# A spectral mixing kernel: the first complex layer in five passes of 128 rows instead of six of 96

## The edit

The six passes of the first layer have three with the imaginary part: high x high, high x rest of the weights, rest x high. The imaginary rest (96 rows) is now cut into three thirds of 32 rows, and three transfers put them below the 96 rows of the other operands (`high` real, `high` imaginary, `rest` real), with the matching rows of weights below theirs; its own pass goes. Since row 96 of `high` is no longer free for the bias, GpSimd makes a second copy of the real high part (`real_high`) with two rows of ones, and the bias goes with the pass of the weights' rest. The imaginary part's transform uses a table with turned sines (`fi`), so that `combine` is one subtraction and one addition over both parts. The next image is loaded one piece per chunk for 12 chunks instead of two per chunk for six.

```diff
+            def pack(n, k):
+                sp.wait_ge(imag_ready, n * NCH + k + 1)
+                cols = slice(0, len(CHUNKS[k]) * P)
+                for i, to in enumerate((high[k % 2][C:P, 0, cols], high[k % 2][C:P, 1, cols], rest[k % 2][C:P, cols])):
+                    sp.dma_start(to, imag_rest[k % 2][i * THIRD:(i + 1) * THIRD, cols]).then_inc(packed[k % 2], 16)
...
             def loads_at(k):
-            return range(max(2 * k - 1, 0), min(2 * k + 1, LOADS))
+            return range(k, min(k + 1, LOADS))
...
                 for k in range(NCH):
                     repeat_t2(n, k)
+                    if k + 2 < NCH:
+                        pack(n, k + 2)
...
+                if n or k >= 2:
+                    pool.wait_ge(packed[k % 2], packed_count(n, k) - 48)
                 pool.wait_ge(x_high, n * NCH + k + 1)
-                for part in range(2):
-                    last = nc.gpsimd.tensor_tensor(rest[k % 2][:, part, 0:m * P], ..., ALU.subtract)
-                last.then_inc(x_rest, 1)
+                nc.gpsimd.tensor_tensor(imag_rest[k % 2][:, 0:m * P], imag, high[k % 2][0:C, 1, 0:m * P],
+                                        ALU.subtract).then_inc(imag_ready, 1)
+                nc.gpsimd.tensor_copy(real_high[k % 2][0:C, 0:m * P], real)
+                nc.gpsimd.tensor_tensor(rest[k % 2][0:C, 0:m * P], real, high[k % 2][0:C, 0, 0:m * P],
+                                        ALU.subtract).then_inc(x_rest, 1)
...
-                terms = [(w1_high, slice(0, C + 1), 0, hi), (w1_rest, slice(0, C + 1), 0, hi),
-                         (w1_high, slice(0, C), 1, hi), (w1_rest, slice(0, C), 1, hi),
-                         (w1_high, slice(0, C), 0, lo), (w1_high, slice(0, C), 1, lo)]
+                terms = [(w1_rest[0:C, 1, :], hi[0:C, 1, :]), (w1_rest[:, 0, :], real_high[k % 2][:]),
+                         (w1_high[:, 0, :], hi[:, 0, :]), (w1_high[:, 1, :], hi[:, 1, :]), (w1_high[:, 2, :], lo[:])]
+                for q, (w, v) in enumerate(terms):
+                    if q == 2:
+                        pe.wait_ge(packed[k % 2], packed_count(n, k))
...
-                nc.vector.tensor_tensor(i[:, :, NCOS:P], i[:, :, 1:HALF], sin_re, ALU.subtract)
-                nc.vector.tensor_tensor(i[:, :, 1:HALF], i[:, :, 1:HALF], sin_re, ALU.add)
-                nc.vector.tensor_tensor(r[:, :, NCOS:P], r[:, :, 1:HALF], sin_im, ALU.add)
-                nc.vector.tensor_tensor(r[:, :, 1:HALF], r[:, :, 1:HALF], sin_im, ALU.subtract).then_inc(combined, 1)
+                nc.vector.tensor_tensor(both[:, :, :, NCOS:P], both[:, :, :, 1:HALF], sines, ALU.subtract)
+                nc.vector.tensor_tensor(both[:, :, :, 1:HALF], both[:, :, :, 1:HALF], sines,
+                                        ALU.add).then_inc(combined, 1)
```

More of the change, by code:

```diff
@@ L48, in fourier_mixer_kernel @@
     SLOT = 2 * P
+    THIRD = C // 3
+    assert C + THIRD == P
     SECOND = 2
@@ L65, in fourier_mixer_kernel @@
     SPLIT = 2.0 ** 11
-    WEIGHTS = 7
-    TABLES = 13
-    FILLS = 26
+    WEIGHTS = 8
+    TABLES = 16
+    FILLS = 30
     def reciprocal_bits(power):
@@ L84, in fourier_mixer_kernel @@
         xs = [sb(f"xs{i}", [C, 2, CK, P]) for i in range(2)]
-        high = [sb(f"high{i}", [C + 1, 2, CK * P], F16) for i in range(2)]
-        rest = [sb(f"rest{i}", [C, 2, CK * P], F16) for i in range(2)]
+        high = [sb(f"high{i}", [P, 2, CK * P], F16) for i in range(2)]
+        rest = [sb(f"rest{i}", [P, CK * P], F16) for i in range(2)]
+        imag_rest = [sb(f"imag_rest{i}", [C, CK * P], F16) for i in range(2)]
+        real_high = [sb(f"real_high{i}", [C + 2, CK * P], F16) for i in range(2)]
         t1_high = [sb(f"t1_high{i}", [P, CK * P], F16) for i in range(2)]
@@ L99, in fourier_mixer_kernel @@
                     .rearrange("p (c h) -> p c h", c=GC) for i in range(UB)]
-        w1_high = sb("w1_high", [C + 1, 2, 2 * C], F16)
-        w1_rest = sb("w1_rest", [C + 1, 2, 2 * C], F16)
-        b1_row = sb("b1_row", [C + 1, 2 * C])
+        w1_high = sb("w1_high", [P, 3, 2 * C], F16)
+        w1_rest = sb("w1_rest", [C + 2, 2, 2 * C], F16)
+        b1_rows = sb("b1_rows", [C + 2, 2 * C])
+        b1_half = sb("b1_half", [C + 2, 2 * C], F16)
+        b1_second = sb("b1_second", [C + 2, 2 * C])
         w2_t1_high = sb("w2_t1_high", [P, 2 * C], F16)
@@ L109, in fourier_mixer_kernel @@
         fx_scaled = sb("fx_scaled", [P, P])
+        fx_turned = sb("fx_turned", [P, P])
         tables = {name: sb(name, [P, P], F16) for name in
-                  ("fh_high", "fh_rest", "fh_low", "gh_high", "gh_rest", "gh_low",
+                  ("fh_high", "fh_rest", "fh_low", "fi_high", "fi_rest", "fi_low", "gh_high", "gh_rest", "gh_low",
                    "ge_high", "ge_rest", "ge_low", "go_high", "go_rest", "go_low")}
         fh = [tables[f"fh_{part}"] for part in ("high", "rest", "low")]
+        fi = [tables[f"fi_{part}"] for part in ("high", "rest", "low")]
         gh = [tables[f"gh_{part}"] for part in ("high", "rest", "low")]
@@ L120, in fourier_mixer_kernel @@
         sums = sb("sums", [P, LOADS])
-        magnitude = sb("magnitude", [P, CL * H])
+        magnitude = sb("magnitude", [P, CL * H], BF16)
         b2_rows = sb("b2_rows", [P, 2 * C])
@@ L124, in fourier_mixer_kernel @@
         b2_back = sb("b2_back", [P, 2 * C])
-        b_masks = sb("b_masks", [P, 2])
-        single = sb("single", [P, 18])
+        b_masks = sb("b_masks", [P, 4])
+        single = sb("single", [P, 19])
         def column(i, n=1):
@@ L134, in fourier_mixer_kernel @@
         back_of = column(11)
[L135 to L140, removed]
+        of_scale = column(12, 6)
+        scaled = [sb(f"scaled{i}", [P, 8]) for i in range(2)]
+        scale, lam, minus_lam, b2_by, b2_high_by, y_scale, b1_by = ([t[:, i:i + 1] for t in scaled] for i in range(7))
+        by_scale = [t[:, 1:7] for t in scaled]
+        back = [t[:, 7:8] for t in scaled]
+        first_row, sign_of_half = b_masks[:, 2:3], b_masks[:, 3:4]
+        minus_back = column(18)
         b_bounds = sb("b_bounds", [P, 2])
@@ L184, in fourier_mixer_kernel @@
         fx_ready = sem("fx_ready")
+        fx_turned_ready = sem("fx_turned_ready")
         b1_ready = sem("b1_ready")
@@ L199, in fourier_mixer_kernel @@
         x_rest = sem("x_rest")
+        imag_ready = sem("imag_ready")
+        packed = [sem(f"packed{i}") for i in range(2)]
         c_done = sem("c_done")
@@ L314, in twice_count, with packed_count @@
             return 32 * (n * repeated(NCH - 1 - (NCH - 1 - k) % 2) + repeated(k))
+        def packed_count(n, k):
+            of_image = (NCH + 1 - k % 2) // 2
+            return 16 * 3 * (n * of_image + k // 2 + 1)
         def at_once_count(n, k):
@@ L381, in _ @@
             for dst, src in ((mir[:], mirror), (fh[0][:], f_h_high), (fh[1][:], f_h_rest), (fh[2][:], f_h_low),
+                             (fi[0][:], f_i_high), (fi[1][:], f_i_rest), (fi[2][:], f_i_low),
                              (gh[0][:], g_h_high), (gh[1][:], g_h_rest), (gh[2][:], g_h_low),
@@ L387, in _ @@
                 load_ring(i)
+            pack(0, 0)
+            pack(0, 1)
             for n in range(IMAGES):
@@ L405, in _ @@
                     i = n * GROUPS + g
+                    if GROUPS - 3 <= g < GROUPS - 1:
+                        pack(n + 1, g - GROUPS + 3)
                     store_ring(i)
@@ L422, in _ @@
             fills += [(t[:], 0.0) for t in w2_t2_bias]
-            fills += [(t[C:C + 1, 0, :], 1.0) for t in high]
+            fills += [(t[C:C + 2, :], 1.0) for t in real_high]
+            fills += [(first_row, 0.0), (sign_of_half, -1.0)]
+            fills += [(b_masks[C:C + 1, 3:4], 1.0)]
             for t in t2_rest:
@@ L429, in _ @@
                               (t[row + 32:row + 33, cols], 2.0 ** BIAS_POWER / SPLIT)]
-            fills += [(w1_rest[C:C + 1, 0, :], 0.0), (w1_high[C:C + 1, 0, :], 0.0)]
+            fills += [(w1_rest[C:C + 2, 0, :], 0.0), (b_masks[C:C + 2, 2:3], 1.0), (b_masks[C:C + 1, 2:3], 0.0)]
             assert len(fills) == FILLS
@@ L445, in split_x @@
                                           xs[k % 2][:, :, 0:m, :].rearrange("c r k m -> c r (k m)")).then_inc(x_high, 1)
+                if n or k >= 2:
+                    pool.wait_ge(packed[k % 2], packed_count(n, k) - 48)
                 pool.wait_ge(x_high, n * NCH + k + 1)
-                m = len(CHUNKS[k])
-                for part in range(2):
-                    last = nc.gpsimd.tensor_tensor(rest[k % 2][:, part, 0:m * P],
-                                                   xs[k % 2][:, part, 0:m, :].rearrange("c k m -> c (k m)"),
-                                                   high[k % 2][0:C, part, 0:m * P], ALU.subtract)
-                last.then_inc(x_rest, 1)
+                real, imag = (xs[k % 2][:, part, 0:m, :].rearrange("c k m -> c (k m)") for part in range(2))
```

(72 more changed lines are left out.)

4 lines of the change are left out of this document (2 added, 2 removed).

## What the kernel has to compute

```python
xs = jnp.fft.rfft2(xf32, axes=(1, 2))
...
o1r = jax.nn.relu(jnp.einsum('bxyhi,hio->bxyho', xr, w1[0]) - jnp.einsum('bxyhi,hio->bxyho', xi, w1[1]) + b1[0])
o1i = jax.nn.relu(jnp.einsum('bxyhi,hio->bxyho', xi, w1[0]) + jnp.einsum('bxyhi,hio->bxyho', xr, w1[1]) + b1[1])
o2r = jnp.einsum('bxyho,hoi->bxyhi', o1r, w2[0]) - jnp.einsum('bxyho,hoi->bxyhi', o1i, w2[1]) + b2[0]
o2i = jnp.einsum('bxyho,hoi->bxyhi', o1i, w2[0]) + jnp.einsum('bxyho,hoi->bxyhi', o1r, w2[1]) + b2[1]
...
out = jnp.fft.irfft2(softshrink(zr) + 1j * softshrink(zi), s=(H, W), axes=(1, 2)) + bias
```

## Baseline

| what | us or share |
|---|---|
| time, median of 3 (lowest to highest) | 604.86 (604.46 to 605.53) |
| the profiled execution's own time | 606.86 |
| its span on the slowest core (all: 594.7 to 605.0) | 605.0 |
| TensorE busy | 577.5 (95%) |
| VectorE busy | 523.4 (87%) |
| ScalarE busy | 447.4 (74%) |
| GpSimd busy | 340.8 (56%) |
| chain that ended last: TensorE | 78% |
| of it, second layer L603 | 16% |
| of it, first layer, `t1` L566 and `t2` L559 | 13% and 7% |
| small transfers that repeat `t2_high` (32 KB), issue to landing | 1.9 |
| loads of the next image into `xt` (512 KB), issue to landing | 6.4 |

### One profiled run, no edit

How to read it: one execution, slowest core, us unless ns; L and a number is a source line. 1 busy time by engine, 2 the same in 40 slices (tenths; PEclk the granted TensorE clock), 3 DMA queues, 4 the chain that set the end, 5 groups by cost and what they waited for, 6 DMA issues and landing times.

```text
span 605.0 us, 16465 instructions; the slowest of 8 cores (594.7 to 605.0 us)
## 1 busy us (share of the span) xinstructions
PE 577.5 (95%) x6474; PEld 497.2 (82%) x6474; DVE 523.4 (87%) x1132; ACT 447.4 (74%) x828; POOL 340.8 (56%) x416
## 2 busy tenths in 40 slices
PE   6989999999999999999999899999999999999795
PEld 5978788779997788879999688778999787876794
DVE  1767888899998699999999699999999889998797
ACT  4666778887776588887778488888777656767584
POOL 4027566514569566640557966660456976663297
PEclk9999999999999899999999999999999999999799
DMA  8956820002885681130777564021477300000155
GB/s 244 270 141 152 198 69 15 12 8 90 222 240 175 187 222 25 41 91 2 212 230 241 174 221 113 16 66 59 134 226 248 130 14 15 15 15 10 37 192 192
DMA packets 43207, 75.08 MB, mean 124 GB/s; under 512 B 7445, under 2 KB 15354, under 8 KB 43130
## 3 DMA queue, kind: packets, MB, share of 16 engines
q1 hardware_dynamic: 42976, 73.96, 41.7%
q10 hardware_dynamic: 154, 0.07, 0.0%
HBM read 44.98 MB, written 25.17 MB: 116 GB/s over the span
## 4 chain that ended last, share of the span: by engine, by line
PE 78%; DVE 10%; POOL 5%; ACT 2%; issue 2%; DMA 1%; SPq 0%; POOLq 0%; ACTq 0%
PE banks L603 16%; PE banks L566 13%; PE banks L503 13%; PE banks L559 7%; PE banks L529 4%; PE banks L620 3%; PE banks L622 3%; PE banks L621 3%; PE banks L534 3%; PE banks L533 3%; PE banks L535 3%; POOL rest L449 2%; PE banks L634 2%; PE banks L635 2%; PE banks L636 2%
## 5 line engine op out<-in xcount | busy, mean ns | idle before, releaser
L449 POOL TENSOR_TENSOR rest<-xs,high 96x512 f16<-96x512 f32 (+2 forms) x136 | 148.5, 1111 | 37.3 <-ACT high L742 32.5
L444 POOL CAST high<-xs 96x1024 f16<-96x1024 f32 x60 | 62.0, 1033 | 95.6 <-PE banks L566 95.6
L457 POOL TENSOR_TENSOR ring<-ring,above 128x252 f32<-128x252 f32 x72 | 48.4, 672 | 105.2 <-DVE ring L1051 105.0
L1011 DVE SCALAR_TENSOR_TENSOR banks<-banks,scaled,above 128x768 f32<-128x768 f32 (+1 forms) x60 | 60.7, 1011 | 27.5 <-ACT above L767 27.5
L620 PE MATMUL banks<-gh_high,zt 128*128 128x128 f16 x384 | 71.3, 223 | 5.8 <-DVE zt L1034 5.8
L503 PE MATMUL banks<-fx_scaled,xt 128*128 128x128 f32 x576 | 75.0, 276 | 0.0
L767 ACT ACTIVATE above<-banks,scaled 128x768 f32<-128x768 f32 (+1 forms) x60 | 53.4, 890 | 25.9 <-PE banks L603 25.0
L621 PE MATMUL banks<-gh_rest,zt 128*128 128x128 f16 x384 | 71.2, 223 | 0.0
L622 PE MATMUL banks<-gh_low,zt 128*128 128x128 f16 x384 | 71.2, 223 | 0.0
L503 PEld LDWEIGHTS banks<-fx_scaled,xt 128*128 128x128 f32 x576 | 69.3, 192 | 0.6
L533 PE MATMUL banks<-fh_high,yt 128*128 128x128 f16 x384 | 67.1, 219 | 2.7 <-DVE xs L988 2.7
(11 more groups left out here) (170 smaller groups left out, 1844.5 us busy)
## 6 DMA issues: line engine op xcount, KB each, us to landing
xt<-x SPq DMA_DIRECT2D x47, 512.0 KB, 6.4
ring<-x SPq DMA_DIRECT2D x72, 256.0 KB, 4.2
out<-ring SPq DMA_DIRECT2D x72, 256.0 KB, 3.1
out<-xt SPq DMA_DIRECT2D x24, 256.0 KB, 2.1
t_high<-t_high SPq DMA_DIRECT2D x116, 32.0 KB, 1.9
xt<-x SPq DMA_DIRECT2D x2, 256.0 KB, 3.4
zt<-w SPq DMA_DIRECT2D x1, 192.0 KB
zt<-w SPq DMA_DIRECT2D x1, 144.0 KB
```

Of the source, the lines that this page charges most:

```text
L444: nc.gpsimd.tensor_copy(high[k % 2][0:C, :, 0:m * P], xs[k % 2][:, :, 0:m, :].rearrange("c r k m -> c r (k m)")).then_inc(x_high, 1)
L449: last = nc.gpsimd.tensor_tensor(rest[k % 2][:, part, 0:m * P], xs[k % 2][:, part, 0:m, :].rearrange("c k m -> c (k m)"), high[k % 2][0:C, ...
L1011: nc.vector.scalar_tensor_tensor(d, d, lam[n % 2], above[:, 0:m, :], ALU.add, ALU.min).then_inc(z_ready, 1)
```

## Expected

The prediction took TensorE to bound the kernel in the loop over chunks. Its terms, -21.5 (pass) + 5.5 (images' beginnings) + 1 (start) + 2 (VectorE and ScalarE), gave -13 us: 592 us, range 586 to 599.

## Timing with the edit

Run time stayed within half a per cent, up by 0.34%.

The changed kernel takes 606.75 us (median of 21 runs; the kernel before 604.57 in 21 runs of the same time). The ratio is 1.0034, with a 95% interval of 1.0019 to 1.0049: a third of a per cent slower, about 2 us.

The account below looks back on a forecast made before the run.

Parts of the forecast that it names:

- The pass saves 0.33 us a chunk: First layer in the chunk loop: removing the sixth pass gives 0.33 us per full chunk, 21.5 us over four images.
- The transfers hide in the steady loop: Steady chunk loop: transfers land in about 1.9 us and hide in over 4 us of slack, so cost nothing there.
- At the beginning of an image the packed rows land some 0.3 us behind GpSimd: Third chunk of each image: packed rows land 0.3 us late, part of 5 to 6 us over four images.
- GpSimd's copy costs at the images' beginnings: Each image's start: one more conversion per chunk, about 0.55 us, makes three splits 1.3 us longer together.
- ScalarE and VectorE come close, 2 us: Loop with period near 4.84 us: ScalarE needs about 4.8 us where it sums the next image; costs 2 us.
- The start costs 1 us: Program start: more small steps before the first layer cost 1 us.
- The strongest way to slower: Every chunk: small transfers queue behind 512 KB loads, TensorE waits; 34 us, time about 617 us; slower given 0.07.
- the first term: First layer, all chunks of four images: the removed sixth pass saves 21.5 us.

## Looking back

### Why the prediction was wrong

The forecast was 592 us (586 to 599). Measured was 606.75 us, a ratio of 1.0034 (1.0019 to 1.0049) to the kernel before, so the direction was wrong as well. The main cause: the packing transfers, which move the imaginary rest below the other operands, cost 12 us (9 to 15). With them left out and all else of the change in place, the ratio fell from 1.0034 to 0.9837 (three executions of 594.16, 594.38 and 597.55 us).

- **The pass saves 0.33 us a chunk.** It does in the steady loop: a step fell from 5.17 to 4.85 us (5.58 to 5.26 in the first image). But the sum took this for all chunks, 21.5 us. With transfers and GpSimd's copy both out the kernel was 15 us faster than before (ratio 0.9754), and the 16 steps at the beginnings and ends of the loops (between the first four chunks and to the last one, in each image) gained 2.6 us (74.5 to 71.9) where 0.33 us each makes 5.3. With the copy in place they gain nothing: putting the sixth pass back in the first three chunks and the last of each image made no measurable difference (0.9823 against 0.9837). The term was some 3 us too large.
- **The transfers hide in the steady loop.** Nearly, as long as the next image's loads are spread. In the middle of the loops the changed kernel is 1.7 us slower than the one without transfers. The packed rows themselves come in time there. What comes late are the small transfers before the second layer: SyncE holds the next image's load back until the packing transfers are issued, so that it stands just ahead of these small ones (issued within 2 us behind a load they take 2.9 us to land, otherwise 1.9 us). With the loads as before, two in a step, the whole took 622.97 us (1.0284).
- **At the beginning of an image the packed rows land some 0.3 us behind GpSimd.** This is the step that failed. It counted one landing of 1.9 us against GpSimd's remaining work and looked at the third chunk only. Between the data and the passes at the third chunk lie two issues of 0.5 to 0.6 us each and the landing of 1.86 us, 3.1 us in all on the slowest core, so that the rows land 1.4 us behind GpSimd's last operation; the two half-width passes that need no packed rows cover 0.4 us. And the first chunk, which did not wait before, now waits 2.4 us in the second image, 1.3 us in the third and fourth and 1.8 us at the start, because its transfers are issued and land when TensorE is already there. On the slowest core TensorE waited 13.1 us for packed rows in 11 waits. The sum also left out what such a wait does to the clock: after the one of 2.4 us TensorE ran most of the next 4 us at 1.2 instead of 2.4 GHz, and so on every core. A core spends 5.5 us at the lower level between 50 and 540 us, 2.6 us without the transfers and 1.3 us in the kernel before; by that an estimated 1.5 of the 12 us are the clock's.
- **GpSimd's copy costs at the images' beginnings.** The price, 1.3 us an image for three splits and 5 to 6 us with the transfers' delay, fits what the copy is worth once the transfers are gone: 5 us (ratios 0.9837 with it and 0.9754 without; the ends of the loops 76.6 and 71.9 us). With the transfers in place the copy's removal showed no clear gain (606.97 us, 1.0010, against 1.0034). In that profile the ends were 2.7 us shorter and the start 1.9 us later, which is within the spread of starts: the two costs lie in part behind each other and do not simply add.
- **ScalarE and VectorE come close, 2 us.** Near in size. Without any transfer the steps of the second and third image are 4.85 us at first and 5.02 us in the later part; in the last image, which sums no next one, they stay at 4.85. Some seven steps of 0.17 us in two images are 2.4 us. That ScalarE's sums do it is read from this contrast, not from a run of its own.
- **The start costs 1 us.** In the profiles it is 2.0 us later on the mean of the cores, but the starts spread from 37.4 to 43.0 us over the cores of the kernel before alone, and two kernels with nearly the same start (the two with six passes at the ends) differ by 2.1 us. The small steps added are visible (a second bias operation of 0.43 us); the rest is open.
- **The strongest way to slower was the shared queue: packing transfers behind the large loads, half a microsecond in every chunk.** The queue was a part of it, but in another way: the packing transfers delayed the loads, and the loads the second layer's transfers, which cost 2.6 us of waits on a core and not 34. It was given too small a chance because its cost was looked for in the steady loop, where there is slack, and not where the slack ends.

Between the forecast gain of 13 us and the measured loss of 2 us lie 15 us. The transfers, 12 us where about one was counted, are 11 of them; the first term, 3 us too large, and the start, 1 us more than counted, have the size of the rest.

What stays open: in the kernel with six passes at the ends and packing only in chunks 3 to 15 (603.41 us, 0.9955), these transfers cost 8 us, 5.8 of them in the middle of the loops, whereas in the changed kernel the middle loses only 1.7 us. There the loss sits at the ends of the loops (5.4 us) and between one image's last chunk and the next one's first (6.7 us). Why removing the waits at the ends brings more of them into the middle was not isolated; that the loops then run against the queue at other moments is a guess. No kernel was run that issues the load ahead of the wait for the packing data, which by the order in the queue should spare the second layer's waits. And the 12 us were not split by runs into issue, landing and clock.

### What to carry to other kernels

A transfer that takes the place of a matmul pass must be priced from the moment its data exist to the first pass that needs them: the issues ahead of it in its queue, its own issue and the landing. In the steady loop of a kernel with double buffers that may cost nothing, so look for it where the loop begins and ends, and where TensorE is not the last to arrive the saved pass is worth nothing either. Before giving small latency-bound transfers to a queue, count its issues per step and what large loads stand ahead of them. A wait in the program of the issuing engine also holds back every transfer behind it, and can put a large load just ahead of a small transfer that somebody needs. And costs found behind the same wait must not be summed or dismissed one at a time: a copy that was worth nothing measurable became worth 5 us when the transfers before it were gone.

### What the runs showed of the hardware

- SyncE needs time for each issue: 0.57 us is the median for the 32 KB transfers between SBUF tiles (0.51 to 1.64 us), and 0.33 to 1.46 us were seen for loads of 256 and 512 KB in the changed kernel. Six in a step filled 4.0 us of it in one case. The Trainium skill ("DMA: Bandwidth & Descriptors", section "Issuing engines are not separate DMA queues") has all issuing engines' transfers run on the same 16 DMA engines, so that another issuing engine would only save issue time. No run here shows it, since none moved the transfers to another engine.
- A small transfer lands later behind a large one: the transfers of 32 KB that repeat `t2_high` took 1.9 us in the median before and 2.7 us in the changed kernel, there 2.9 us when a load had been issued less than 2 us ahead of them and 1.9 us otherwise; those of `imag_rest` took 1.7 to 3.9 us.
- After a wait of 2.4 us TensorE's granted clock fell to the lower level: 0.57 on the mean from 190 to 194 us, where passes of 128 columns took 0.31 instead of 0.22 us.
- A matmul of 512 columns with 96, 98 or 128 rows follows the next after the same 0.22 us. The added rows cost TensorE nothing here, which is what made the packing look cheap.
- One subtraction of 96x504 on VectorE takes 0.66 us, two of 96x252 take 0.80.
